# Prologue of a four-layer graph network in another order: P for all tiles, then Q, then part of W3, beside the first gathers

**Profile.** How to read it: one execution, slowest core, us unless ns; L and a number is a source line. 1 busy time by engine, 2 the same in 40 slices (tenths; PEclk the granted TensorE clock), 3 DMA queues, 4 the chain that set the end, 5 groups by cost and what they waited for, 6 DMA issues and landing times. The chain is left out here.

```text
span 1349.6 us, 18750 instructions
## 1 busy us (share of the span) xinstructions
PE 1244.1 (92%) x5884; PEld 999.6 (74%) x5884; DVE 1026.9 (76%) x1806; ACT 853.1 (63%) x766; POOL 678.2 (50%) x472
## 2 busy tenths in 40 slices
PE   2963999999999999999999999699799896999998
PEld 1853877777777777777777787478588785888886
DVE  3222799999999999999999999856776247847444
ACT  1123999999999999999999999528632111311310
POOL 0017778888888888888888881241230000011000
PEclk9986999999999999999999999899999997999999
DMA  5768777777777777777777775249200420000001
GB/s 199 261 216 189 165 147 143 154 155 155 154 152 155 157 155 158 152 152 149 150 147 154 153 138 132 33 177 332 84 35 0 179 69 31 17 1 2 1 19 60
DMA packets 99306, 171.52 MB, mean 127 GB/s; under 512 B 34338, under 2 KB 39632, under 8 KB 99240
## 3 DMA queue, kind: packets, MB, share of 16 engines
q0 software_dynamic: 69840, 103.30, 39.2%
q1 hardware_dynamic: 28256, 65.10, 13.8%
q10 hardware_dynamic: 1144, 2.27, 0.5%
HBM read 133.34 MB, written 37.11 MB: 126 GB/s over the span
## 5 line engine op out<-in xcount | busy, mean ns | idle before, releaser
L513 POOL DMA_INDIRECT w_raw<-q_dram,idx_all x168 | 349.3, 2079 | 53.6 <-issue 44.7
L817 PE MATMUL ps_x<-wA_hi,hT_hi 128*128 128x512 f32 x668 | 270.3, 405 | 1.3 <-DVE hT_lo L589 1.3
L817 PE MATMUL ps_x<-wA_hi,hT_lo 128*128 128x512 f32 x668 | 264.4, 396 | 0.0
L817 PE MATMUL ps_x<-wA_lo,hT_hi 128*128 128x512 f32 x668 | 264.0, 395 | 0.0
L505 POOL DMA_INDIRECT w_raw<-p_dram,idx_all x168 | 173.8, 1034 | 148.3 <-issue 145.7
L817 PEld LDWEIGHTS ps_x<-wA_hi,hT_hi 128*128 128x128 f32 x668 | 125.6, 188 | 33.9 <-issue 1.7
L817 PEld LDWEIGHTS ps_x<-wA_hi,hT_lo 128*128 128x128 f32 x668 | 125.5, 188 | 30.2
L817 PEld LDWEIGHTS ps_x<-wA_lo,hT_hi 128*128 128x128 f32 x668 | 125.5, 188 | 28.4
L596 DVE TENSOR_TENSOR x<-ps_x,b 128x512 f32<-128x512 f32 x167 | 113.6, 680 | 25.8 <-PE ps_x L817 25.7
L779 PE MATMUL ps_x<-ident,w_raw 128*128 128x128 f32 x672 | 103.0, 277 | 31.0 <-DMA w_raw<-q_dram,idx_all 23.4
L1501 POOL TENSOR_TENSOR tmp_n<-X,gam 128x512 f32<-128x512 f32 x10 | 13.8, 1388 | 228.4 <-DVE t_be L1586 183.5
(11 more groups left out here) (290 smaller groups left out, 2876.1 us busy)
## 6 DMA issues: line engine op xcount, KB each, us to landing
ea_raw<-in_eaT SPq DMA_DIRECT2D x84, 128.0 KB, 4.3
adj_dram<-adj_sb POOLq DMA_DIRECT2D x42, 210.2 KB, 9.6
adj_dram<-zeros SPq DMA_DIRECT2D x11, 640.5 KB, 4.5
U_lo<-adj_dram SPq DMA_DIRECT2D x10, 640.0 KB, 6.9
adjT_dram<-adjT_sb SPq DMA_DIRECT2D x10, 640.0 KB, 7.3
adjT_rest<-adjT_dram SPq DMA_DIRECT2D x7, 640.0 KB, 9.5
w_raw<-in_w SPq DMA_DIRECT2D x4, 1024.0 KB, 9.9
w_raw_g<-in_w SPq DMA_DIRECT2D x4, 1024.0 KB, 10.1
```

The source lines that it names most:

```text
L513: g.indirect_dma_start(G[:, b.slot, c * D:(c + 1) * D], None, q_dram, bass.IndirectOffsetOnAxis(ap=idx_all[:, i:i + 1], axis=0), compute_o ...
L817: last = t.matmul(ps_x2[c % 2][:, :], h[:, b.slot, e], w[:, k, :], start=(k == 0 and i == 0), stop=(k == KD - 1 and i == 2))
```

**Starting point.**

| | before |
|---|---|
| median of 3 runs (lowest to highest) | 1352.21 us (1351.47 to 1355.33) |
| profiled execution, its span | 1351.38 us, 1349.6 us |
| PE, VectorE (DVE), ScalarE (ACT), GpSimd (POOL) busy | 1244.1, 1026.9, 853.1, 678.2 us |
| HBM read, written | 133.34 MB, 37.11 MB |

**Task.**

```python
def _L0_gnn_ref(x, edge_index, edge_attr, W1, b1, W2, b2, W3, b3, W4, b4, gamma, beta):
    src, dst = (edge_index[0], edge_index[1])
    edge_feat = jnp.concatenate([x[src], x[dst], edge_attr], axis=-1)
    h = mish(edge_feat @ W1 + b1)
    messages = mish(h @ W2 + b2)
    agg = jax.ops.segment_sum(messages, dst, num_segments=x.shape[0])
    u = mish(jnp.concatenate([x, agg], axis=-1) @ W3 + b3)
    out = u @ W4 + b4
    y = x + out
    ...  # layer norm, then three more layers
```

**Change tried.** P of all tiles is formed first, then Q of all, then x W3a + b3 of tiles 6 to 9, which is stored to HBM and read back in `first_layer`. GpSimd gathers P rows of blocks 0 and 1 once all P tiles have been stored, and adds Q rows of block 0 once all Q tiles have been, inside the prologue. The edge phase gathers from block 1 (Q) and block 2 (P) on, and at its end gathers two blocks more, with wrapped numbers. Clears move from SP's queue to ScalarE's, one tile for each P product from the second on, and are waited for only at the first window. The weights W1a come in four slices; indices are loaded from SP, before most of the nodes; edge attributes of two blocks are loaded in the prologue. ZE = 5, ZM = 6, R = 10.

```diff
+                for r in range(R):
+                    sp.wait_ge(p_evac, r + 1)
+                    store(p_dram, r, r, st_out[r % OUTS])
+                sp.wait_ge(w2_low, KD)
+                sp.dma_start(w2_raw[:, :, :], by_slices(w03[0:D, :])).then_inc(w3_in, 16)
...
-                sp.wait_ge(zero_out, 32 * (DROWS // P))
...
+                for m in range(R):
+                    wait(st_out[m % OUTS], 16 * (m // OUTS + 1))
+                wait(w_lo_ready, 2 * KD)
+                wait(idx_ready, 1)
+                for b in range(2):
+                    for c in range(TE):
+                        gather(g, G, idx_all, p_dram, b, c, b * 2 * TE + c, p_in[b][c])
+                for m in range(R, 2 * R):
+                    wait(st_out[m % OUTS], 16 * (m // OUTS + 1))
+                for c in range(TE):
+                    wait(p_in[0][c], 16)
+                    gather(g, G, idx_all, q_dram, 0, c, TE + c, q_in[0], compute_op=ALU.add)
...
+                for r in range(R):
+                    if r + 1 < R:
+                        x_high(r + 1)
...
+                    slot_free(act, r)
+                    act.wait_ge(m_out, r + 1)
+                    a.copy(o_sb[:, r % OUTS, :], ps_o[r % 2][:, :]).then_inc(p_evac, 1)
+                    if r >= CLEAR_FROM:
+                        clear(r - CLEAR_FROM)
...
+                    product(r, r, 0, w_lo_ready if r == 0 else None)
+                pe.wait_ge(w_lo_ready, 2 * KD)
+                for r in range(R):
...
+                    product(R + r, r, KD)
+                for r in range(ZM, R):
...
+                    product(2 * R + i, r, 0, w3_lo if i == 0 else None)
...
                 def gather_q(b):
-                    if b.real():
+                    if 1 <= b.k < NB + 1:
...
-                for r in range(ZE, R):
-                    if r + 1 < R:
+                for r in range(ZE, ZM):
+                    if r + 1 < ZM:
                         turn_x(r + 1)
```

More of the change, by code:

```diff
@@ L43 @@
 ZE = 5
+ZM = 6
+OUTS = 4
+CLEAR_FROM = 1
 LAG = 3
@@ L159, in gnn @@
         adjT_held = sb("adjT_held", [P, 2 * KD * D])
-        w3b_in, w4_in, vec_in = (sem(n) for n in ("w3b_in", "w4_in", "vec_in"))
+        w3b_in, w4_in, vec_in, zero_out = (sem(n) for n in ("w3b_in", "w4_in", "vec_in", "zero_out"))
+        p_in = [[sem(f"edge_p_in{i}{c}") for c in range(TE)] for i in range(2)]
+        q_in = [sem(f"edge_q_in{i}") for i in range(2)]
         edge_sems, edge_numbers = [], top.enter_context(ExitStack())
@@ L177, in gnn @@
             b2 = sb("b2", [P, D], F32, edges)
+            ea_raw = sb("ea_raw", [P, 2, BE], F32, edges)
+            ea_in = [edge_sem(f"edge_ea_in{i}") for i in range(2)]
             prep_sems = []
@@ L199, in gnn, with gather, load_edge_attr @@
                      adjT_held, adj_held, adjT_dram, (b3, gam, bet), b4, g1, be1, w21, b21, w22, b22, w31, b31, w32, b32, out)
+def gather(g, G, idx_all, rows, slot, c, i, done, **op):
+    g.indirect_dma_start(G[:, slot, c * D:(c + 1) * D], None, rows,
+                         bass.IndirectOffsetOnAxis(ap=idx_all[:, i:i + 1], axis=0), **op).then_inc(done, 16)
+def load_edge_attr(sp, ea_raw, eaT, slot, number, done):
+    for half in range(2):
+        sp.dma_start(ea_raw[half * ED:(half + 1) * ED, slot, :], eaT[:, bass.ds(number * BE, BE)]).then_inc(done, 16)
 def prepare(nc, sb, pb, prep_sem, ident, eps_col, half_pi, relT, srcT, qT, idx_all, base_f, base_i, npass, iota_src,
-            X, w_raw, w2_hi, w2_lo, wc_hi, wc_lo, b2, x, src, dst, w0a, w0b, w0c, b01, w02, b02, p_dram, q_dram, agg_dram, adj_dram):
+            X, w_raw, zeros, w2_hi, w2_lo, wc_hi, wc_lo, b2, b3, x, src, dst, w0a, w0b, w0c, b01, w02, b02, w03, b03,
+            p_dram, q_dram, z0_dram, agg_dram, adj_dram, zero_out, p_in, q_in, eaT, ea_raw, ea_in):
     with ExitStack() as ctx:
@@ L227, in prepare @@
-        (z_ready, ident_ready, b_in, idx_in, pad_set, dve, w_hi_ready, w_lo_ready, idx_tr, t_ready, hi_ready, lo_ready,
-         p_ready, q_ready, p_evac, q_evac, zero_out, w2_in, w2_split) = [
+        ps_o = [pb(f"ps_o{i}", [P, D], ctx) for i in range(2)]
+        (z_ready, ident_ready, b_in, b2_in, b3_in, idx_in, pad_set, dve, w_hi_ready, w_lo_ready, idx_tr, idx_ready, t_ready, hi_ready,
+         lo_ready, m_out, p_evac, q_evac, z_evac, w2_in, w2_split, w2_low, w3_in, w3_hi, w3_lo, z_out, turn) = [
@@ L229, in prepare @@
             prep_sem("prep_" + n) for n in (
-                "z_ready", "ident_ready", "b_in", "idx_in", "pad_set", "dve", "w_hi_ready", "w_lo_ready", "idx_tr", "t_ready",
-                "hi_ready", "lo_ready", "p_ready", "q_ready", "p_evac", "q_evac", "zero_out", "w2_in", "w2_split")]
-        w_in, p_out, q_out = ([prep_sem(f"prep_{n}{i}") for i in range(2)] for n in ("w_in", "p_out", "q_out"))
+                "z_ready", "ident_ready", "b_in", "b2_in", "b3_in", "idx_in", "pad_set", "dve", "w_hi_ready", "w_lo_ready", "idx_tr",
@@ L233, in prepare, with slot_free @@
+                "idx_ready", "t_ready", "hi_ready", "lo_ready", "m_out", "p_evac", "q_evac", "z_evac", "w2_in", "w2_split",
+                "w2_low", "w3_in", "w3_hi", "w3_lo", "z_out", "turn")]
+        w_in = [prep_sem(f"prep_w_in{k}") for k in range(KD + 1)]
         x_in = [prep_sem(f"prep_x_in{r}") for r in range(R)]
+        st_out = [prep_sem(f"prep_st_out{u}") for u in range(OUTS)]
+        G = w_raw[:, :, :].rearrange("p (u k) d -> p u (k d)", u=2)
+        def slot_free(eng, m):
+            if m >= OUTS:
+                eng.wait_ge(st_out[m % OUTS], 16 * (m // OUTS))
@@ L237, in _ @@
             def _(sp):
[L238 to L243, removed]
-                    if b.real():
[L245 to L263, removed]
-                sp.wait_ge(zero_out, 32 * (DROWS // P))
+                def load_x(r):
+                    sp.dma_start(X[:, cols(r)], x[r * P:(r + 1) * P, :]).then_inc(x_in[r], 16)
+                def store(rows, r, m, done):
+                    sp.dma_start(rows[r * P:(r + 1) * P, :], o_sb[:, m % OUTS, :]).then_inc(done, 16)
@@ new lines, in _ @@
+                load_x(0)
+                load_x(1)
+                sp.wait_ge(pad_set, 2)
+                for raw, dram_idx in ((dst_i, dst), (src_i, src)):
+                    sp.dma_start(raw[0:NB - 1, :], dram_idx[0:(NB - 1) * BE].rearrange("(b e) -> b e", e=BE)).then_inc(idx_in, 16)
+                    sp.dma_start(raw[NB - 1:NB, 0:LASTE], dram_idx[(NB - 1) * BE:E].rearrange("(b e) -> b e", b=1)).then_inc(idx_in, 16)
+                for r in range(2, R):
+                    load_x(r)
@@ new lines, in _ @@
+                sp.dma_start(w2_raw[:, :, :], by_slices(w02)).then_inc(w2_in, 16)
+                for half in range(2):
+                    sp.dma_start(wc_raw[half * ED:(half + 1) * ED, :], w0c).then_inc(w2_in, 16)
+                sp.dma_start(b1[:, :], bcast(b01)).then_inc(b_in, 16)
+                sp.dma_start(b2[:, :], bcast(b02)).then_inc(b2_in, 16)
+                sp.dma_start(b3[:, :], bcast(b03)).then_inc(b3_in, 16)
+                for b in range(2):
+                    load_edge_attr(sp, ea_raw, eaT, b, b, ea_in[b])
@@ new lines, in _ @@
+                for r in range(R):
[4 more added lines that the diff above has]
+                for r in range(R):
+                    m = R + r
+                    sp.wait_ge(q_evac, r + 1)
+                    store(q_dram, r, m, st_out[m % OUTS])
+                for r in range(ZM, R):
+                    sp.wait_ge(z_evac, r - ZM + 1)
+                    store(z0_dram, r - ZM, 2 * R + r - ZM, z_out)
@@ L266, in _ @@
+                for u in range(OUTS):
+                    sp.wait_ge(st_out[u], 16 * (2 * R // OUTS))
+                sp.wait_ge(z_out, 16 * (R - ZM))
+                sp.wait_ge(b2_in, 16)
             @block.gpsimd
@@ L268, in _, with wait @@
                 g = nc.gpsimd
+                def wait(s, v):
+                    pool.wait_ge(s, v)
+                    pool.sem_inc(turn, 1)
                 g.memset(ident[:, :], 0.0).then_inc(ident_ready, 1)
@@ L285, in then, with low, x_low, index_rows @@
                     dve_.wait_ge(dve, n[0])
[L287 to L301, removed]
+                def low(k):
+                    dve_.wait_ge(w_hi_ready, k + 1)
+                    v.tensor_tensor(w_lo[:, k, :], w_raw[:, k, :], w_hi[:, k, :].bitcast(F32), ALU.subtract).then_inc(w_lo_ready, 1)
+                def x_low(r):
+                    dve_.wait_ge(hi_ready, r + 1)
+                    v.tensor_tensor(xT_lo[:, r, :], ps_t[r % 2][:, :], xT_hi[:, r, :].bitcast(F32), ALU.subtract).then_inc(lo_ready, 1)
+                def index_rows():
+                    dve_.wait_ge(idx_in, 64)
+                    v.tensor_copy(src_f[:, :], src_i[:, :])
+                    then(v.tensor_copy(dst_f[:, :], dst_i[:, :]))
+                    v.tensor_reduce(bounds[:, 0:1], dst_f[:, :], AX.X, ALU.min)
```

(190 more changed lines are left out.)

109 lines of the change are left out of this document (35 added, 74 removed).

**Forecast.** Where the change acts, TensorE (PE) and the wait for the first gathered rows were taken to bound the kernel in turn. 1352 - 19 (front) - 6 (first graph layer) = 1327 us, range 1316 to 1341 us.

**After the run.** Faster: a run takes 1.4% less time than it did.

| | before | after |
|---|---|---|
| median (lowest to highest), 4 runs each | 1351.84 us (1350.59 to 1355.33) | 1334.0 us (1331.4 to 1334.98) |
| ratio after / before, 95% interval | | 0.9861 (0.9838 to 0.9884) |
| span of the profiled execution | 1349.6 us | 1329.7 us |
| PE, VectorE, ScalarE, GpSimd busy | 1244.1, 1026.9, 853.1, 678.2 us | 1249.7, 1034.8, 854.3, 665.9 us |

A forecast was written before the change was run, and what follows sets the result against it.

The forecast's parts named there:

- P first, then gathers under Q and W3, brings the steady edge loop 19 us earlier: Prologue: first transposes of gathered rows at 95 us instead of 114, the stretch to the steady loop unchanged; 19 us gained.
- PE's end: Prologue: P starts at about 12 us; ten P, ten Q and four W3 products take 75 us, ending near 87 us.
- The hand-over: Prologue: after PE ends near 87 us, last store and hand-over bring the first transposes of gathered rows near 92 us.
- The way from there to the steady loop: From first transposes of gathered rows to the steady loop: stays 18.9 us, as second-block Q rows and first activations still arrive.
- the collisions on the clears and stores: Prologue DMA: clears and stores will collide, adding 3 us, so first transposes come at 95 us.
- A tile's four transposes: Prologue on PE: four transposes of a tile take 0.60 us, beside 2.87 us for one product.
- Four W3 products leave a layer where PE is full, but DMA takes half of it back: 6 us: Start of first graph layer: 11.5 us of PE work leaves, full DMA engines and read-back reduce this; 6 us counted.
- DMA did bind as feared: First graph layer: DMA engines at 1.00 in 920 to 930 us, and 1 MB more read back there, 3 us.
- In the edge loop nothing changes: Edge loop: no change in time, so no term for it in the sum.
- Extra gathers at the loop's end fall into GpSimd's slack: End of the edge loop: GpSimd's slack absorbs the extra gathers, so no time is added.

**Why the prediction was right, and which step failed.**

The forecast was 1327 us, range 1316 to 1341; measured were 1334.0 us, against 1351.84 before. The direction and both places of the gain were right. One step was wrong, that nothing changes in the edge loop and at its end, and it cost 6 us; two sizes, 3 us too large in front and 3.5 us too small in the first graph layer, cancelled each other, which was luck.

*P first, then gathers under Q and W3, brings the steady edge loop 19 us earlier.* Right; it measured 16.0 us (first second-layer product at 116.72 us instead of 132.72). This is the main cause of the gain: PE's idle time before the first gathered rows fell from 23.36 to 6.30 us. PE's products began 21.7 us sooner (7.79 us instead of 29.49), since the index transposes, for which it had waited 21.0 us, no longer stood ahead of them; its prologue work ended at 90.6 us as before (90.5), with four products of W3 more in it. How much the earlier start, the order of P before Q and the gathers inside the prologue each give was not tested apart. PE's end was forecast at 87 us, with products from 12 us on. They began at 7.79 us, but the DMA engines were full from 10 to 20 us (337 GB/s), so a node tile was waited for 4.66 us, and in the first two products a matmul started every 0.43 us instead of every 0.23 us (the granted clock was 0.50 in the second, the lower of the two levels; for the first the profile shows 1.00). The hand-over took 6.3 us and not 5: the last store of a W3 product landed at 94.99 us, 4.4 us after PE's end. The way from there to the steady loop took 19.8 us, not 18.9. The forecast had put the collisions on the clears and stores, but the 4.66 us stood ahead of the first clear, issued at 23.9 us, and were a matter of the loads. A tile's four transposes had been put at 0.60 us, their modelled length; by the starts they take 0.36 us.

*Four W3 products leave a layer where PE is full, but DMA takes half of it back: 6 us.* Too small. With the products left in the first layer and all else changed, the kernel took 1341.56 us, ratio 0.9923 against 0.9861: these four alone are worth some 8 us. The stretch from the layer's start to the first adjacency tile fell by 9.8 us (18.65 to 8.85), and doing them in the prologue cost 1.8 us. What ends that stretch now is not PE but VectorE: the tile waits for a sum that stands behind four splits of weights, which take 6.3 us beside GpSimd's additions (up to 1.76 us each; 0.68 us where no addition ran beside them). With the rows loaded by SP instead of GpSimd, PE stood idle there for 3.3 us and the stretch was the same 8.85 us. DMA did bind as feared: the engines were full, and at the fifth adjacency tile PE waited 2.25 us, as it had not before, for a copy that an earlier store had held up. (A wait of 1.95 us at the eighth tile had its like before, 2.15 us.) In this stage 3.4 us of the lead went. But 3.1 us came back later, part of it in a stretch that before ran at a granted clock of 0.52 and after at 1.00. What decides the clock there was not tested, and the forecast had no reason for it.

*In the edge loop nothing changes.* This step failed: 4.6 us were lost there. Every second block took 17.67 us instead of 17.39. VectorE has 0.2 us to spare in a block before the window sums wait for it, and the gathers, which start at another point of the block since the change, end beside its one-hots (the tiles that mark each edge's source and place) and hold them up: 7.4 us in all instead of 3.5. PE loses time nowhere in the loop but where the window sums wait for VectorE. This is shown, not only argued. With PE's wait for the edge attributes put back to its old place, the blocks still alternated. With the gathers started 2.8 us later against PE, the loop became 1.9 us shorter, with 6.3 us 3.9 us longer. With the rows loaded by SP instead of GpSimd, at the same 152 GB/s, the blocks took 17.40 us again and 36 of them 628.0 us, against 632.5 us after and 628.1 us before; scattered rows and adding were left out with GpSimd's gathers. The loss does not go by the sum that is held up (8.8 us at the start where the loop became shorter); how much of it VectorE makes up before the sums was not worked out. Busy shares do not show this: VectorE was at 96% in the loop both times, and GpSimd's slack, by which the extra gathers were dismissed, was not what mattered there.

*Extra gathers at the loop's end fall into GpSimd's slack.* This failed too: a further 1.4 us went between the last block and the start of the first layer (49.0 us before, 50.5 after). PE waited 2.31 us instead of 1.05 at the layer's start: GpSimd's last instruction of the edge phase ended at 879.33 us, 0.3 us before PE went on, where before it had ended 3.4 us before. With the rows loaded by SP the stretch took 48.8 us, so it is GpSimd's lateness. Whether the two extra blocks or the new phase make GpSimd late was not tested apart.

The sum, in trace time: 16.0 - 4.6 - 1.4 + 9.8 - 3.4 + 3.1 = 19.5 us. The forecast of 25 had 19 + 6.

**What to carry to other kernels.**

Work whose inputs are there early is best put where an engine waits for a transfer: the four products cost 1.8 us under the Q gathers and 9.6 us at their old place. When a loop is bound by one engine and a second has only some tenths of a microsecond to spare, a change outside the loop that shifts the phase of a third can cost several microseconds in it, so compare the pitch of the loop's turns and not only where it starts. Read it turn by turn: 0.28 us in every second block is under the size of any wait that a list of waits brings up, and is plain in the distances.

**What the runs showed of the hardware.**

GpSimd's gather instructions hold up VectorE's short one-hots (f16 source, one tensor), though they share no data: an `oh_src` that falls on the end of a gather takes 0.48 instead of 0.32 us and ends within 0.12 us of it. A Q gather on GpSimd takes between 1.54 and 2.74 us in the loops before and after; after the change the 72 of 144 that take over 2.15 us run mainly beside VectorE's `hT_lo` and `m` (differences and products of 128x1024 tiles). Loads issued by SP do nothing of the kind: when SP loaded the rows, no `oh_src` or `oh_win` was over length. In the first graph layer VectorE's splits of weights take up to 1.76 us beside additions on GpSimd, and these 1.72 us, where 0.68 and 1.28 us are seen when they do not meet.

The Trainium skill, page "SBUF — State Buffer", section "Who interferes with whom", says that VectorE in a mode with two ports and GpSimd share a pair of SBUF ports as an exclusive lock, held for the whole instruction. The traces agree that one waits for the other; which mode an instruction ran in they do not show. For the gathers they do not agree on the length: in a long block of the kernel after, an `oh_win` at 395.77 us takes its usual 0.24 us inside a gather that runs from 395.54 to 396.52 us, and only the one-hot at that gather's end is held up, by 0.16 us. Here the measurement decides: the delay is a matter of where the gather ends.
